# When the other half's operand sums run, and when the third and fourth x tile are asked for, in an eight-core attention and FFN kernel

### What is the reference?

```python
xn = _layernorm(x)                       # x: (8, 2048, 2048)
# attention branch
Xn = _layernorm(xn, gamma, beta)
Q, K, V = split(Xn @ W_in + b_in)
K, V = _rotary(K), _rotary(V)            # first half of the columns
A = 0.5 * sum(cos_sim(K) * cos_sim(V), axis=-2) + 0.5
s = (A[:, None, :] * Q) @ W_out + b_out + xn
# FFN branch, integer weights
g = silu(qlinear(silu(qlinear(xn, gate)) * qlinear(xn, up), down))
out = x + s * g
```

### Which lines change?

The five operations of set 0 (half 0) move: they ran behind product 6 of units 3, 4 and 5, behind product 2 of unit 6 and behind product 6 of unit 6. Now they run behind product 6 of units 2, 3, 4, 5 and 6. Independently of this, the sync queue no longer waits for the second x tile to land before it issues the loads of the third and fourth.

```diff
-SUMS_AT = {(3, 6): (0, 0), (4, 6): (0, 1), (5, 6): (0, 2), (6, 2): (0, 3), (6, 6): (0, 4)}
+SUMS_AT = {(2 + _w, 6): (0, _w) for _w in range(5)}
...
         load_x(0)
         load_x(1)
         e.dma_start(cst, cst_in).then_inc(d_cst, 16)
-        e.wait_ge(d_x[1], 16)
         load_x(2)
         load_x(3)
         e.wait_ge(d_w[LOADS[1][1]], 32)
```

### What did one profiled run look like?

One profiled execution on the slowest core, in us unless ns is written; L12 is line 12 of the kernel. 1 busy time (PEld: TensorE's weight loads), 2 busy tenths in 40 slices (PEclk: granted clock), 3 DMA queues, 4 the chain that ended last, 5 costly groups with the idle time before them and its releaser, 6 DMA issues.

```text
span 2602.7 us, 36766 instructions; the slowest of 8 cores (2588.2 to 2602.7 us)
## 1 busy us (share of the span) xinstructions
PE 2522.0 (97%) x11908; PEld 1170.0 (45%) x12144; DVE 1428.7 (55%) x2093; ACT 638.1 (25%) x848; POOL 615.6 (24%) x592
## 2 busy tenths in 40 slices
PE   5899999999999999999999999999999999999999
PEld 3444444445444444444444444444444444444444
DVE  4578777755776766776765556553222333222332
ACT  3432223333452433233333323320000000000000
POOL 4555444313220000332320000000000422122131
PEclk9999999999999999999999999999999999999999
DMA  9716343659873655867757554536776645565532
GB/s 232 160 37 106 68 86 73 106 116 201 181 163 69 126 92 111 156 147 153 156 90 131 103 97 87 101 99 186 186 216 204 206 137 164 165 192 176 159 98 69
DMA packets 134714, 351.72 MB, mean 135 GB/s; under 512 B 15872, under 2 KB 56960, under 8 KB 125824
## 3 DMA queue, kind: packets, MB, share of 16 engines
q0 software_dynamic: 28400, 118.54, 29.0%
q1 hardware_dynamic: 75024, 150.07, 19.4%
q10 hardware_dynamic: 31104, 80.75, 9.7%
HBM read 392.32 MB, written 98.57 MB: 189 GB/s over the span
## 4 chain that ended last, share of the span: by engine, by line
PE 87%; DVE 5%; DMA 4%; issue 2%; ACT 1%; POOL 0%; DVEq 0%; SPq 0%; ACTq 0%; POOLq 0%
PE ps L1460 52%; PE ps L1565 23%; PE ps L1554 8%; PE ps L1427 2%; DMA x_h<-x 2%; DMA x_t<-x 1%; DMA wB<-wv 1%; DVE sumB L850 1%; DMA wB<-wq 1%; DVE xT L850 0%; DVE bnst L765 0%; DVE wS L864 0%; DVE m L948 0%; DVE wA L877 0%; PE ps L1454 0%
## 5 line engine op out<-in xcount | busy, mean ns | idle before, releaser
L1565 PE MATMUL ps<-wdB,hT 128*128 128x512 bf16 x2760 | 605.0, 379 | 2.9
L1460 PE MATMUL ps<-xT,wS 128*128 128x512 bf16 x2010 | 480.1, 379 | 3.9 <-ACT m4s L1253 1.0
L1565 PEld LDWEIGHTS ps<-wdB,hT 128*128 128x128 bf16 x2816 | 275.5, 98 | 332.2
L1460 PEld LDWEIGHTS ps<-xT,wS 128*128 128x128 bf16 x2048 | 200.1, 98 | 244.5 <-issue 3.8
L1460 PE MATMUL ps<-xT,wA 128*128 128x512 bf16 x1000 | 240.4, 381 | 12.9 <-DVE m L948 11.7
L1460 PE MATMUL ps<-xT,wB 128*128 128x512 bf16 x1004 | 240.2, 379 | 8.5 <-DVE wS L865 6.2
L1460 PE MATMUL ps<-sumB,wA 128*128 128x512 bf16 x1006 | 240.3, 379 | 0.9
L1460 PE MATMUL ps<-sumB,wB 128*128 128x512 bf16 x999 | 239.8, 379 | 1.3
L1460 PE MATMUL ps<-sumB,wS 128*128 128x512 bf16 x1001 | 238.9, 379 | 1.2
L1379 ACT ACTIVATE fst<-fst 128x512 f32<-128x512 f32 x64 | 40.3, 630 | 789.7 <-DVE fst L1118 789.7
L1118 DVE TENSOR_TENSOR fst<-ps,sdB 128x512 f32<-128x512 f32 x64 | 44.2, 691 | 337.9 <-PE ps L1565 317.1
(11 more groups left out here) (107 smaller groups left out, 2625.8 us busy)
## 6 DMA issues: line engine op xcount, KB each, us to landing
wdB<-wd_scr ACTq DMA_DIRECT2D x24, 1408.0 KB, 14.4
wA<-wg POOLq DMA_DIRECT2D x49, 512.0 KB, 7.0
wB<-wu POOLq DMA_DIRECT2D x49, 512.0 KB, 10.0
h_scr<-hst ACTq DMA_DIRECT2D x176, 128.0 KB, 3.2
wd_scr<-wd POOLq DMA_DIRECT2D x64, 352.0 KB, 12.2
hT<-h_scr ACTq DMA_DIRECT2D x16, 1408.0 KB, 14.3
x_t<-x SPq DMA_DIRECT2D x16, 1024.0 KB, 13.1
x_h<-x SPq DMA_DIRECT2D x32, 512.0 KB, 10.9
```

Source lines behind the costliest of these rows:

```text
L1460: ins = e.matmul(ps[bank], a[:, k, :], b[:, k, :], start=(first and k == 0), stop=(last and k == 7), skip_group_check=not (first and last))
L1565: ins = e.matmul(ps[O_BANKS[t % 8]], hT[il // 4][:, k, il % 4 * 128:(il % 4 + 1) * 128], wdB[SLOT_OF[n]][:, k, :], start=(k == 0), stop=(k ...
```

### What were the times without the change?

| | before |
|---|---|
| time, median of 3 | 2601.94 us |
| time of the profiled execution | 2604.39 us |
| its span, slowest core | 2602.7 us |
| spans of the other cores | 2588.2 to 2600.3 us |
| mean granted TensorE clock | 0.995 to 0.997 |
| PE busy | 2522.0 us (97%) |
| DVE busy | 1428.7 us (55%) |
| ACT busy | 638.1 us (25%) |
| POOL busy | 615.6 us (24%) |
| DMA, mean of the span | 135 GB/s |

### What was expected?

TensorE was taken to bound the kernel (97% busy, 87% of the chain of waits). 5.6 us off from the operand sums and 1 us from the stretch before unit 0 led to 2595.5 us, range 2590 to 2601.

### Did it help?

About level: a run takes 0.21% less time than it did.

| | before | after |
|---|---|---|
| time, median of 23 runs each | 2602.28 us | 2598.04 us |
| median of those at the usual clock (18 and 13) | 2602.1 us | 2597.2 us |
| ratio of the times, 95% interval | | 0.9979 (0.9970 to 0.9987) |
| profiled span, slowest core (core 4 in both) | 2602.7 us | 2595.0 us |
| spans of the eight cores | 2588.2 to 2602.7 us | 2586.2 to 2595.0 us |

The account below looks back on a forecast made before the run.

Parts of the forecast that it names:

- my two terms: Operand sums on VectorE in units 0 to 7, 5.6 us off; stretch before unit 0, 1 us gained.
- the sums: VectorE's operand sums around units 3 to 7: spreading them singly takes 7.6 - 1 - 1 = 5.6 us off.
- the head: Stretch before unit 0: third and fourth x tiles asked for some 10 us sooner, 1 us gained, within -3 and +4.
- an ordinary stop that stays: PE waiting for VectorE behind a single sum, in the stretch around unit 7: 1 us remains after the change.
- a new one in unit 3: PE waiting for VectorE in unit 3, which gets a sum behind it for the first time: 1 us added.
- The reason I gave for it: Unit 6 carries two sums, making DVE late for its tail; PE then stands 0.72 and 5.17 us in unit 7.
- The first half of the step: Before unit 0, PE stands 7.91 us for the third and fourth x tiles; asked for sooner, that pair comes sooner.
- The second half: Before unit 0, the chain goes through a later x tile's 17.68 us transfer awaiting the second weights; most is reordering.
- the way to the other side: First two x tiles and first weights slip by several us sharing engines; 8 us lost before unit 0, giving 2604 us.

### Why was the prediction right, and where it was wrong?

**The main cause of the outcome.** The kernel became 0.2% faster (ratio 0.9979; medians at the usual clock 2602.1 and 2597.2 us) because VectorE no longer has three operand sums to do in the time of one and a half units, and so PE's stop in unit 7 on core 4 went from 5.17 to 0.73 us. With the sums moved alone, units 0 to 7 took 100.8 us in place of 107.5 us and the ratio was 0.9975; that is all of the gain. Asking for the third and fourth x tile at once took 2 us of it back: alone, it had a ratio of 1.0007 and moved the mean start of unit 0 from 171.3 to 173.75 us.

**Time and range.** I predicted 2595.5 us, 6.4 us less than before, in a range of 2590 to 2601 (my two terms add to 6.6 us). The measured 2598.04 us (median of all 23) is inside, and the direction is right; the gain, 4.9 us by the medians at the usual clock, is three quarters of the forecast. Part of the closeness is luck: the sums gave 1.1 us more than I counted and so hid a third of the 3 us by which I missed the head.

**The sums: 5.6 us forecast, 6.7 us measured.** I had read the price from the stretch itself: 35 matmul records fewer than in an undisturbed stretch of the same length, 7.6 us, less 1 us for an ordinary stop that stays and 1 us for a new one in unit 3. On core 4 unit 7 had taken 7.6 us more than a plain unit; an ordinary stop costs 0.7 to 0.9 us; the difference on that core was 6.0 us. The other cores gained up to 1.6 us more, since most of them were granted a clock of 0.89, not 0.94, in that stretch before, behind a stop of the same 5.17 us. Counting matmuls in the stretch took in the stop and the slow clock behind it together. The 5.17 us stop alone would have been too little.

**The reason I gave for it was wrong in one step.** I blamed the two sums in unit 6's slots, the one behind product 2 making VectorE late for the tail. With both of these kept and only the sum ahead of them moved away, units 0 to 7 took 100.4 us, not 107. With the two adjacent ones kept and the last taken from behind them, they took 102.7 us. It takes all three in a row: VectorE has about 2.3 us free in a unit, and the debt of three operations met in unit 7. In that debt are 2.8 us by which two operations of VectorE ran longer beside GpSimd's additions (3.35 for 2.28 us and 2.42 for 0.68 us); no run tells their share of the stop.

**The head: the step that failed.** I counted 1 us gained there, within -3 and +4, and it lost 2.0 us in the mean (1.4 us on the latest core): inside my bounds, on the other side of zero. The first half of the step was right: the second pair's transposes began 3 us sooner. The second half, that most of the rest is mere reordering because the path then runs through a later tile whose load waits for the second weights, left out what the sooner pair sets off. GpSimd issues the third weight load behind the scaling of that pair, so it went out at 31.1 to 32.7 us in place of 33.4 to 37.7 us, just as x tiles 4 to 7 were released by a wait of their own that had not moved. They shared the DMA engines, and the statistics of x tile 6, which the later tiles follow, began at a mean of 51.7 us in place of 49.5. With nothing but that weight load held back to about 36 us, they began at 47.3 us, and unit 0 started at a mean of 171.1 us again. With the tiles asked for as soon as the fourth tile had landed instead, the mean was 167.2 us. I had named a loss in the head as the way to the other side, but put it on the first tiles and the first weights. The first tiles were hardly late: the second tile's statistics began at a mean of 12.11 us after and 11.96 before. The first weights were, and PE stood 6.01 us for them, but it still reached the second pair's transposes 3 us sooner than before.

The Trainium skill, "DMA: Bandwidth & Descriptors", section "SWDGE vs HWDGE vs iDMA", says that transfers issued by GpSimd and those of the sync queue enter different queues inside each DMA engine, which goes round them in turn. The traces agree as far as they go: a weight load of GpSimd's queue that goes out about 3 us sooner makes the sync queue's x tiles land later (tile 6 is begun 2.2 us later in the mean, and 4.4 us sooner with only that load held back); the taking of turns itself no row shows.

### What carries over to other kernels?

Where a helper engine is over 80% busy (here 9.8 of 12.09 us) and feeds the one that bounds the kernel, work put into its slots is paid from the free time per unit; spread it so that each piece is followed by enough free time, and look at when a slot runs, not at the unit it is named after. A missing count of matmul records over a stretch prices a stop together with the slow clock behind it. When a wait in front of a transfer is removed, follow what the sooner data lets others issue: if the next batch has a gate that does not move, the sooner issue meets it there.

### What was not expected of the hardware?

A full share of the DMA engines can go with few GB/s. GpSimd issues the weight loads, and they turn f32 into bf16 on the way. From 22 to 28 us they had the DMA engines almost to themselves after the change (the sync queue, with the last of the second pair of x tiles, took 1.5 to 5.1% of the engines' time). The eight cores moved 165 to 173 GB/s then, with the engines' share at 0.98 to 1.04; in the kernel before x tiles took 17 to 48% of it beside them and the same stretch moved 191 to 244 GB/s. With mostly x tiles on the engines, from 31 to 34 us in the kernel whose later tiles were asked for early, it was 279 to 337 GB/s at 0.94 to 1.02. The profile counts what lands, 512 KB for a weight load that reads 1 MB of f32, so by an estimate from these sizes the reading side of the weight loads ran at some 330 to 345 GB/s. The low figure is thus no sign of slow engines by itself, and a comparison of GB/s between loads that convert and loads that don't has to count both sides.

VectorE's sums and GpSimd's additions to `sqacc` slow each other. In the kernel before two additions ran from 224.80 to 227.48, a sum started among them at 226.37, and that sum took 3.26 us; at 239.35 a sum started just ahead of the second addition and took 2.28 us, but the two additions took 4.55 us in place of 2.68. GpSimd's rows of that kernel:

```profile
224.80 2.68 POOL L612 TENSOR_TENSOR sqacc<-sqacc,sqb 128x512 f32<-128x512 f32 x2 [1.74 <-ACT sqb L1167]
...
238.20 4.55 POOL L612 TENSOR_TENSOR sqacc<-sqacc,sqb 128x512 f32<-128x512 f32 x2 [1.90 <-ACT sqb L1167]
```

The Trainium skill, "SBUF — State Buffer", section "SBUF: two separate sides", tells of a port pair that VectorE, in an operation with two SBUF inputs, and a GpSimd operation that reads SBUF hold one at a time for a whole instruction. The rows agree: the one that came second is longer by about what was left of the other (the sum by 1.0 us with 1.1 us of the additions left), and the first is not.
